# Attention and ternary FFN on eight cores: the order of V, QK and output projections within a head

**Trace summary.** The page is one execution under the profiler, slowest core; times in us unless marked ns, Lnnn a source line. Parts: engine busy times, 40 slices in busy tenths (PEclk is TensorE's granted clock), DMA queues, the critical chain, the costliest instruction groups (busy, mean ns, idle before and its releaser), DMA issues.

```text
span 286.4 us, 5266 instructions; the slowest of 8 cores (285.7 to 286.4 us)
## 1 busy us (share of the span) xinstructions
PE 280.3 (98%) x1770; PEld 254.5 (89%) x1770; DVE 217.1 (76%) x447; ACT 186.7 (65%) x363; POOL 186.3 (65%) x155
## 2 busy tenths in 40 slices
PE   7999999999999999999999999999999999999995
PEld 7878988888989898989989898989898999899995
DVE  5778798787868777787868787777868686576874
ACT  1558688677795956667667667676665756584452
POOL 3603869755738196987969696979798786481200
PEclk9999999999999999999999999999999999999999
DMA  7851666748666454545475353447352513300002
GB/s 175 220 165 38 165 136 172 173 107 227 136 183 163 127 129 108 133 103 132 116 192 166 82 143 105 119 126 196 105 129 71 128 45 95 92 2 1 0 2 73
DMA packets 19690, 34.23 MB, mean 120 GB/s; under 512 B 4624, under 2 KB 6672, under 8 KB 19664
## 3 DMA queue, kind: packets, MB, share of 16 engines
q1 hardware_dynamic: 19136, 32.79, 45.3%
q0 software_dynamic: 384, 0.98, 1.4%
q10 hardware_dynamic: 144, 0.13, 0.1%
HBM read 13.70 MB, written 0.52 MB: 50 GB/s over the span
## 4 chain that ended last, share of the span: by engine, by line
PE 85%; DVE 4%; SPq 4%; DMA 2%; ACT 2%; issue 2%; POOL 1%; DVEq 0%; POOLq 0%; ACTq 0%
PE pj L805 38%; PE scores L805 17%; PE z_bank L940 16%; PE scores L971 4%; SPq L432 4%; DMA arena<-probs 2%; PE pj L981 2%; PE z_bank L822 2%; PE pj L816 2%; PE scores L908 1%; PE z_bank L925 1%; DVE probs L749 1%; PE pj L893 1%; ACT k_hi L613 1%; PE scores L835 1%
## 5 line engine op out<-in xcount | busy, mean ns | idle before, releaser
L553 POOL TENSOR_TENSOR probsT_lo<-arena,probsT_hi 128x1024 fp32r<-128x1024 f32 (+3 forms) x60 | 92.4, 1574 | 51.6 <-ACT probsT_hi L646 51.6
L635 ACT ACTIVATE probs<-scores,neg_max 128x256 f32<-128x256 f32 (+3 forms) x60 | 47.8, 796 | 27.6 <-DVE neg_max L740 27.4
L740 DVE CUSTOM_DVE_ANT_0 scores<-scores,hidden_keys 128x256 f32<-128x256 f32 (+1 forms) x64 | 52.6, 824 | 13.2 <-PE scores L805 13.1
L749 DVE STREAM_TRANSPOSE probs<-probs 128x256 f32<-128x256 f32 (+3 forms) x60 | 50.4, 842 | 12.8 <-ACT probs L635 12.6
L646 ACT ACTIVATE probsT_hi<-arena 128x1024 fp32r<-128x1024 f32 (+3 forms) x60 | 42.4, 734 | 0.6 <-DMA arena<-probs 0.5
L621 ACT ACTIVATE v_hi<-pj 128x512 fp32r<-128x512 f32 x32 | 19.1, 598 | 28.7 <-PE pj L805 26.4
L805 PE MATMUL pj<-xT_hi,w_qk_hi 128*128 128x512 f32 x90 | 35.5, 394 | 0.1
L805 PE MATMUL pj<-xT_lo,w_qk_hi 128*128 128x512 f32 x90 | 35.3, 393 | 0.0
L940 PE MATMUL z_bank<-probsT_lo,v_hi 128*128 128x64 f32 (+3 forms) x112 | 35.2, 315 | 0.0
L940 PE MATMUL z_bank<-probsT_hi,v_lo 128*128 128x64 f32 (+3 forms) x112 | 35.2, 314 | 0.0
L805 PE MATMUL scores<-k_hi,q_hi 128*128 128x512 f32 (+1 forms) x96 | 34.8, 362 | 0.4 <-ACT probs L635 0.3
(11 more groups left out here) (124 smaller groups left out, 702.2 us busy)
## 6 DMA issues: line engine op xcount, KB each, us to landing
arena<-probs SPq DMA_DIRECT2D x228, 80.0 KB, 2.1
raw_qkv<-wqkv SPq DMA_DIRECT2D x24, 256.0 KB, 3.5
raw_ff<-w SPq DMA_DIRECT2D x3, 704.0 KB, 6.8
raw_o<-wo SPq DMA_DIRECT2D x8, 256.0 KB, 3.6
raw_ff<-w SPq DMA_DIRECT2D x2, 640.0 KB, 5.8
arena<-xk SPq DMA_DIRECT2D x4, 256.0 KB, 4.5
arena<-probs POOLq DMA_DIRECT2D x12, 80.0 KB, 2.8
stream<-xq SPq DMA_DIRECT2D x1, 512.0 KB, 5.6
```

Source lines behind the costliest of these rows:

```text
L553: gp.tensor_tensor(turned_probs("lo", r), cells_of(turned[h % 2], r), turned_probs("hi", r).bitcast(f32), ALU.subtract).then_inc(pl_done, 1)
L635: sc.activation(cells_of(probs[h % 2][:, :], i), by_cell(src), ACT.Exp, bias=neg_max[:, h, i:i + 1], scale=-1.0, accum_out=row).then_inc(s ...
L740: ve.tensor_tensor_reduce(out=tile, in0=tile, in1=hidden_keys[:, S - keys_of(i):], scale=1.0, scalar=LARGEST, op0=ALU.add, op1=ALU.min, ac ...
L749: ve.transpose(own, own).then_inc(tr_done, 1)
```

**Timings so far.**

| | before |
|---|---|
| median of 3 runs | 288.31 us (288.19 to 288.31) |
| profiled execution | 288.23 us, span 286.4 us, all cores 285.7 to 286.4 us |
| PE busy | 280.3 us (98%) |
| DVE busy | 217.1 us (76%) |
| ACT busy | 186.7 us (65%) |
| POOL busy | 186.3 us (65%) |
| PE waits the profile shows | 2.8 us in four waits |

**Task.**

```python
# x: (4, 1024, 256); 16 heads of 128; causal; all in f32
h = layernorm(x)
k, q, v = W_K h, W_Q h, W_V h                 # per head
attn = softmax(mask(k.q) / sqrt(128))
x = x + W_O (attn v)                          # all heads summed
g = layernorm(x)
x = x + quantize(w3) (sigmoid(quantize(w1) g) * (quantize(w2) g))   # weights -1, 0, 1
```

**Patch.** In the repeated part of each head's list the second V product moves from the end to directly behind the first one. QK2 follows QK1 directly, and the two output projections stand last. On VectorE the second half of the output projection takes the place that the second V product had between score tiles 0 and 1 of the next head; on ScalarE the copies of the probabilities (PH) are laid out between the new positions. The other lists stay, but for one step that names what is carried into the last part; a guard skips steps of heads below 0.

```diff
 PE_HEAD = [
     ("S", 0, 0), ("S", 0, 1), ("AV", -2, 0), ("AV", -2, 1), ("S", 0, 2), ("S", 0, 3), ("AV", -2, 2), ("AV", -2, 3), ("V", 0, 0),
-    ("QK", 1, 0), ("QK", 1, 1), ("O", -2, 0), ("QK", 1, 2), ("O", -2, 1), ("V", 0, 1),
+    ("V", 0, 1), ("QK", 1, 0), ("QK", 1, 1), ("QK", 1, 2), ("O", -2, 0), ("O", -2, 1),
 ]
 ACT_HEAD = [
-    ("S", 0, 0), ("S", 0, 1), ("W", 0, 4), ("W", 0, 5), ("S", 0, 2), ("S", 0, 3), ("AE", -2, 0), ("V", 0, 0), ("QK", 1, 0),
-    ("PH", -1, 0), ("QK", 1, 1), ("PH", -1, 1), ("PH", -1, 2), ("QK", 1, 2), ("V", 0, 1), ("PH", -1, 3),
+    ("S", 0, 0), ("S", 0, 1), ("W", 0, 4), ("W", 0, 5), ("S", 0, 2), ("S", 0, 3), ("AE", -2, 0), ("V", 0, 0), ("V", 0, 1),
+    ("PH", -1, 0), ("QK", 1, 0), ("PH", -1, 1), ("QK", 1, 1), ("PH", -1, 2), ("QK", 1, 2), ("PH", -1, 3),
 ]
 DVE_HEAD = [
-    ("S", 0, 0), ("V", -1, 1), ("S", 0, 1), ("TR", 0, 0), ("TR", 0, 1), ("S", 0, 2), ("S", 0, 3), ("TR", 0, 2), ("TR", 0, 3),
-    ("AE", -2, 0), ("V", 0, 0), ("R", 0, 0), ("QK", 1, 0), ("QK", 1, 1), ("O", -2, 0), ("QK", 1, 2), ("O", -2, 1),
+    ("S", 0, 0), ("O", -3, 1), ("S", 0, 1), ("TR", 0, 0), ("TR", 0, 1), ("S", 0, 2), ("S", 0, 3), ("TR", 0, 2), ("TR", 0, 3),
+    ("AE", -2, 0), ("V", 0, 0), ("V", 0, 1), ("R", 0, 0), ("QK", 1, 0), ("QK", 1, 1), ("QK", 1, 2), ("O", -2, 0),
 ]
 DVE_AFTER = [
-    ("S", 15, 0), ("V", 7, 3), ("S", 15, 1), ("S", 15, 2), ("R", 15, 0), ("AE", 13, 0), ("T", 15, 0), ("S", 15, 3),
+    ("S", 15, 0), ("O", 12, 1), ("S", 15, 1), ("S", 15, 2), ("R", 15, 0), ("AE", 13, 0), ("T", 15, 0), ("S", 15, 3),
...
     for t in range(2, LAST):
         for kind, at, i in head:
+            if t + at < 0:
+                continue
```

**Effect.** The kernel now needs 0.66% more time.

The changed kernel takes 290.28 us at the median against 288.31 us: ratio 1.0066, 95% interval 1.0051 to 1.008, so 1.97 us slower. The profiled execution took 289.99 us, with a span of 288.2 us on the slowest core (287.4 to 288.2) and a granted clock of 0.998 to 1.000 on all cores.

What follows compares the result with a forecast made beforehand. The prediction took TensorE, always busy mid-kernel, as the bound, so the change could only open a gap: 0.50 us late against 0.20 to 0.39 slack, 12 x 0.28 = 3.4 us, giving 291.7 us, between 288.9 and 293.6.

Steps and rivals of the forecast that it cites:

- The main cause: Ahead of score tile 3: tile 1's exponential ends too late, so TensorE waits 0.1 to 0.3 us in each head.
- The two delays: On VectorE: tile 0 masked 0.30 us late; O1's additions (about 0.80) replacing v_lo (0.60) make tile 1 0.50 late.
- The slack: Between tile 1's exponential and tile 3's first matmul: 0.39 us, of which the weight load uses 0.19; so 0.20 to 0.39.
- the sum over the kernel: Gap ahead of tile 3, likeliest 0.28 us, never given back, in 12 heads: 12 x 0.28 = 3.4 us.
- That TensorE is full: Mid-kernel: TensorE busy all 15.50 us of the slice, no matmul group waits, so a head cannot become shorter.
- The side on which it could have ended otherwise: VectorE's starts pull together by 0.2 us, slack takes all the delay: not slower, 288.2 us; chance within 0.2%: 0.15.

**Why the prediction came out as it did.**

**The main cause, forecast and shown.** The change took the kernel from 288.31 to 290.28 us. It lets VectorE mask score tile 1 later against TensorE; the tile's exponential then ends after TensorE is ready for score tile 3, which writes the same PSUM bank, and TensorE waits 0.24 us in each head. With only the additions of the second output projection moved behind that mask, and all of TensorE's and ScalarE's new order kept, the kernel took 287.37 us in place of 290.28: the whole slowdown is gone. With both projections' additions put ahead of the mask it took 296.38 us.

**The two delays were sized right.** Forecast: tile 0's mask 0.30 us late from the later QK2 (the second half of K) and the first projection behind it, another 0.20 from the second projection's additions in place of the low part of the second V product, 0.50 in all. Measured from tile 0's first matmul: 0.85 us against 0.56, so 0.29 late; tile 1's mask 1.98 us against 1.51, so 0.47 late.

**The slack was a bracket, and the value inside it had no working.** The prediction gave 0.20 to 0.39 us of slack, and a likeliest gap of 0.28 us out of a delay of 0.50, which takes 0.22 for the slack without saying why. The slack is indeed 0.22, so that this value was met is in part luck. The lower bound took the whole length of the weight load, 0.19 us, off the 0.39. In the kernel before, the load of tile 3 starts only 0.12 us ahead of its matmul at 137.46:

```profile
137.34 0.19 PEld L805 LDWEIGHTS scores<-k_hi,q_hi 128*128 128x128 f32 x1
```

Tile 1's exponential ended at 137.07, and a load that waits for it starts 0.05 us behind its end (137.97 and 138.02 in the changed kernel): 137.34 - 137.07 - 0.05 = 0.22 us. The kernels with a gap give the same. With tile 1's mask 1.91, 1.98 and 2.48 us behind tile 0's first matmul, the gaps are 0.17, 0.24 and 0.76 us, so the limit lies at 1.72 to 1.74 us, against 1.51 in the kernel before. The limit is the weight load, not the matmul, and the load starts while an earlier matmul is still under way. By the Trainium skill, "TensorE: Matmul & The Clock Gate", section "Step-by-step: what each phase is for", weight loads are pulled ahead of matmuls in flight; this trace agrees.

**The step that failed is the sum over the kernel.** The prediction took TensorE as full, let only the gap count, summed 12 x 0.28 = 3.4 us and came to 291.7; measured were 1.97 us. The twelve gaps are there, all of them new. Three terms were missing or too large:

- The gap is 0.24 us in eleven heads and 0.16 in one: 11 x 0.24 + 0.16 = 2.8 us in place of 3.4.
- In the first of the 12 heads the kernel before had a wait of its own, which the change takes away: 0.54 us gained.
- The reordered block of V, QK and O takes 8.40 us in place of 8.42: 12 x 0.02 = 0.24 us gained.

2.8 - 0.54 - 0.24 = 2.0 us, against 1.97 measured.

The wait in that first head stands ahead of tile 2, not of tile 3. The kernel before (DVE, then PE: tile 0's first matmul, the last one ahead of tile 2, and the first ones of tiles 2 and 3):

```profile
56.32 0.87 DVE L769 SCALAR_TENSOR_TENSOR stream<-pj,row_rec,stream 128x256 f32<-128x256 f32 x2
57.10 0.42 DVE L740 CUSTOM_DVE_ANT_0 scores<-scores,hidden_keys 128x256 f32<-128x256 f32 x1
...
55.53 0.28 PE L805 MATMUL scores<-k_hi,q_hi 128*128 128x256 f32 x1
...
57.82 0.28 PE L940 MATMUL z_bank<-probsT_lo,v_hi 128*128 128x256 f32 x1
58.41 0.47 PE L805 MATMUL scores<-k_hi,q_hi 128*128 128x512 f32 x1 [0.31 <-ACT probs L635]
...
59.53 0.40 PE L805 MATMUL scores<-k_hi,q_hi 128*128 128x512 f32 x1
```

The first part of the kernel has already done the two V products that the list names ahead of this head, so QK2 stands close to tile 0; with the additions of the second projection behind QK2's low part, tile 0's mask starts 57.10 - 55.53 = 1.57 us behind tile 0's first matmul, in place of 0.56 later on, and tile 2 waits for tile 0's exponential. From tile 0's first matmul to the next block of V, QK and O this head takes 7.82 us in the kernel before and 7.28 in the kernel with the additions behind tile 1's mask, which has no gap in any head; the other cores differ from this by 0.04 us at most. The changed kernel takes 7.51 there, its own gap included. What brings the gain was isolated by a kernel in which the second V product and the second projection of the kernel before changed places: there is no V product in this place in this head, so only the additions move, to behind tile 0's mask. The mask then starts 0.78 us behind tile 0's first matmul, and tile 2 no longer waits.

The same terms give the other kernels to within 0.3 us. Without any gap, 288.3 - 0.54 - 0.24 = 287.5 us; 287.37 and 287.46 us were measured. With 12 gaps of 0.76, 287.5 + 9.1 = 296.6; 296.38 was measured. With V1 and the second projection exchanged, where the block still takes 8.42 us, 288.3 - 0.54 + 12 x 0.17 = 289.8; 289.87 was measured.

**That TensorE is full was read from a figure that cannot show it.** The prediction took from 15.50 us busy in a slice of 15.50 that no matmul group waits. The changed kernel shows the same 15.50 with a gap of 0.24 us in the slice. Nor was the head before the shortest possible: without a gap the new order takes 15.52 us a head in place of 15.54.

**The side on which it could have ended otherwise did not occur.** It needed VectorE's starts to pull together by 0.2 us. They did not: two additions still take 0.79 us from start to start (135.62 to 136.41), and a low part 0.61 (133.89 to 134.50).

**The same reasoning missed on a smaller edit.** Exchanging only the last two products of the kernel before, V1 (the second V product) and the second output projection, was expected to be harmless, since the additions put tile 1's mask back by only 0.19 us. It took 289.87 us. The earlier V1 put its low part directly ahead of tile 0's mask, worth another 0.22 us, and together they passed the slack. That additions between the two masks need not cost anything was shown by another kernel, with additions there and nothing late ahead of the first mask: 287.46 us.

**What to carry to other kernels.**

When a full engine's list is reordered, follow the list of the engine that works behind it: ask what now stands ahead of the operation that frees a shared buffer, and whether the sum of all such shifts passes the slack, taken up to the next weight load. Work that frees nothing soon, here the additions into the residual, belongs behind the operation that does; moving it there turned a loss of 1.97 us into a gain of 0.94, of which 0.54 is a wait in the first head. And sum the entry into the repeated part by itself: the same list has other neighbours there, and a reorder that opens a gap in the middle can close one at the entry.

**What the runs showed of the hardware that was not expected.**

- A gap on TensorE need not lower its busy time. The changed kernel loses 0.24 us per head, and its slice from 127.50 to 143.00 still shows 15.50 of 15.50 us busy, as rows of matmuls that start 0.23 us apart are 0.40 long. By the Trainium skill, "Perfetto Trace Analysis", section "Tensor Engine Instruction (MATMUL, LD_WEIGHTS)", the profile's end of a matmul is computed and not observed; the overlapping rows here fit that. Starts tell of such gaps; busy shares do not.
- The first matmul behind the wait is longer: a row of 0.50 us, and 0.33 us to the next start (138.02 to 138.35), where the same matmul unhindered has 0.40 and about 0.23. So the 0.24 us shows as 0.13 us of a later start (0.48 from the 256-column group before it, 137.54 to 138.02, in place of 137.11 to 137.46, which is 0.35) and about 0.10 us behind it.
